# One transformer block on eight cores: grid work and small steps change places

## The chip, the cores and the metric

One Trainium2 chip, eight cores. Each core computes one of eight sequences by itself; the weights are repeated and no core talks to another. The time is that of the slowest core, in device microseconds (us). The kernel before took 95.25 us, the median of 3 runs (95.21 to 95.31).

## The reference

For x of 256 tokens by 256 features (per core), in float32:

```
h  = LN(x);  x = x + attn_a(h)      # multi-query attention (16 heads of 16, one k/v head), then an
                                    # MLP 256 -> 1024 -> 256 with gelu; LayerNorm with gain and bias
                                    # ahead of each, and a residual
h  = LN(x);  x = x + ffn(h)         # silu(h@gate*s_g) * (h@up*s_u), @down*s_d; weights as fp8 e4m3
h  = LN(x);  x = x + attn_b(h)      # one head of width 256, softmax, output projection, biases
h  = LN(x);  x = x + ffn(h)         # the same weights again
```

The three 8-bit weights (gate, up: 256x768, down: 768x256) come as float32 and have to be rounded to the fp8 grid before use.

## The kernel before, in words

Features or tokens lie on the 128 partitions, in two halves (`HALVES`, i = 0 and 1). Products are made at float32 precision from fp32r parts: a tensor is split into a rounded `hi` and a remainder `lo`, and a product is hi*hi + hi*lo + lo*hi. Usually ScalarE (ACT) copies `hi` out of PSUM and VectorE (DVE) subtracts to make `lo`.

The order is written out by hand. `ORDER` is one list of steps; every engine walks through it and issues its own part of each step, so the list is at once the order of each engine's queue. A step is `name.half` or `name.half.parts`. The names that matter here: `sm`, `mt`, `st`, `pv` are the first attention's scores, maxima, transposed scores and values; `raw` copies the attention's sums out, `ta` and `nrm` transpose and divide them, `ts` transposes them back, `wo` is the output projection; `tr2` transposes the second LayerNorm's output; `fc` and `proj` are the gelu MLP; `bn3`, `var3`, `ln3`, `tr3` are the LayerNorm ahead of the first gated MLP; `gu` and `down` are that MLP, `sc3`, `res3` its scale and residual; `bn4` to `tr4` the next LayerNorm; `vw`, `g`, `cq`, `sb`, `pt`, `out` the second attention; `gv` and `dv` the second gated MLP. `wvo`, `tw`, `mqk` combine weights and biases of the second attention ahead of it: `wvo` parts 0 and 1 are a weight product, part 2 the bias row and most bias vectors, part 3 one more bias vector (`z`, eight products of one column). `warm.n` are products of zeros on TensorE (PE) whose result nobody reads; `WARM` gives bank and number.

Weight work is hung onto steps by tables, and each engine does its entries at the end of the named step: `ACT_PREP`, `DVE_PREP`, `POOL_PREP`. Rounding an 8-bit weight goes in two chunks (0 and 1, each 128x768): on DVE `m` takes the exponent bits into a bf16 buffer (L734), `g` makes the rounding grid of it (L739), `s` subtracts the grid from the weight (L743); then `b` is a DMA issued by POOL that adds the grid back in place (L465); then `c` scales to the 8-bit values, on POOL (`c`, L461) or on ACT as two passes (L533 and L536). gate and down share one grid buffer, up has its own. `wfc` gets its `lo` by an adding DMA from POOL's queue too (L441), in two transfers.

A PSUM bank is refilled only when its last reader is done: `emptied` waits on `last_read` of the fill before in that bank, and does not wait if that fill was a `warm`. For a `tr` step the last reader is DVE's `lo` (`split_lo`). ACT loads a function table ahead of need by a one-column activation at the steps in `NEXT_TABLE` (L670).

Of the kernel before, what the change touches and what calls it, by code (L numbers as in the profile page):

```python
# [29 lines left out]
KT = H // P  # L30
# [29 lines left out]
    fc.0 proj.0 mqk.0 bn3.0 var3.0 bn3.1 var3.1 ln3.0 ln3.1 tr3.0 tr3.1 wvo.0.3  # L60
    gu.0 down.0 sc3.0 res3.0 bn4.0 sc3.1 res3.1 var4.0 bn4.1 var4.1 ln4.0 ln4.1 wvo.0.2 warm.8 tr4.0 warm.9 tr4.1 vw.0
# [8 lines left out]
WARM = {0: (0, 10), 1: (2, 4), 8: (7, 2), 9: (5, 2),  # L70
# [37 lines left out]
def build(nc, x, columns, rows, wq, wkv, wo, wfc, wproj, w_qk_t, w_v, w_out_t, gate_w, up_w, down_w, out):  # L108
    ctx = ExitStack()
    with ctx:  # L110
# [416 lines left out]
        def _(act):  # L527
# [29 lines left out]
            for (step, i), parts in ITEMS:  # L557
# [85 lines left out]
                if step == "wvo" and parts == [3]:  # L643

                    act.wait_ge(*done(("wvo", 0), 3))
                    act.activation(shift[:, KT + 1:2 * KT + 1], bank("wvo", 0, 3)[:, 0:KT], ACT.Copy)\
                        .then_inc(z_raw_ok, 1)
# [49 lines left out]
        def _(dve):  # L697
# [13 lines left out]
            def prepare(part):  # L711
# [6 lines left out]
                if name == "wproj":  # L718
                    whole, hi, lo = (chunk(t, n, CHUNKS[name]) for t in (raw[name], *w[name]))
                    if stage == "h":  # L720
                        dve.wait_ge(loaded[name], 16)
                        dve.tensor_copy(hi, whole).then_inc(wproj_hi_dve, 1)
                    else:
                        dve.wait_ge(*((w_hi_ok[name], n + 1) if n < 3 else (wproj_hi_dve, 1)))
                        dve.tensor_tensor(lo, whole, hi.bitcast(F32), ALU.subtract).then_inc(ready[name], 1)
# [244 lines left out]
        def _(pe):  # L970
# [51 lines left out]
            for (step, i), parts in ITEMS:  # L1022
# [155 lines left out]
                if step == "wvo":  # L1178
# [5 lines left out]
                    for r in parts:  # L1184
# [5 lines left out]
                        else:  # L1190
                            o, b = bank(step, i, r), col["bqkvb"]
                            if r == 2:
                                accumulate([(o[:, 0:H], b[:, 2 * KT + k:2 * KT + k + 1].broadcast_to([P, P]),
                                             raw["wout"][:, k, :]) for k in range(KT)])
                            for t in range(KT):
                                c = slice(P * t, P * t + P)
                                if r == 2:
                                    accumulate([(o[:, H + t:H + t + 1], wqk[:, KT + k, c], b[:, k:k + 1])
                                                for k in range(KT)])
                                else:  # L1200
                                    ins = accumulate([(o[:, t:t + 1], wqk[:, k, c], b[:, KT + k:KT + k + 1])
                                                      for k in range(KT)])
                            if r == 2:
                                ins = accumulate([(o[:, H + KT:H + KT + 1], b[:, k:k + 1].broadcast_to([P, P]),
                                                   b[:, KT + k:KT + k + 1]) for k in range(KT)])
# [186 lines left out]
```

## Time and profile before

| | |
|---|---|
| median of 3 runs | 95.25 us |
| profiled execution | 94.98 us; span of its slowest core (core 2) 93.3 us |
| spans of the 8 cores | 91.5 to 93.3 us, granted TensorE clock 0.994 to 1.000 |
| PE busy | 81.3 us (87% of the span) |
| DVE busy | 71.2 us (76%) |
| ACT busy | 59.7 us (64%) |
| POOL busy | 34.2 us (37%) |
| DMA | 10.93 MB moved |
| a table load of ACT (four in all) | 1.28 us each |

How to read it: the shares are averages over stages with different limits. Times in the rows are microseconds from the start of the span of core 2. The chain of waits is followed back from the last instruction; where it names an engine, the end of the kernel hung on that engine's work at that time. In a timeline, consecutive like instructions are merged (x2), and the bracket at the end is the idle time just before and what ended it. "128x768" is partitions by elements.

### The profile page before, as it was taken

The page shows a single profiled execution, that of the slowest core. Times are in us where ns is not written, and L with a number is a line of the kernel's source. Part 1 is how long each engine was busy: PE and PEld are TensorE (multiplying, and loading weights), DVE is VectorE, ACT ScalarE, POOL GpSimd, SP SyncE. Part 2 cuts the span into 40 slices and gives each one's busy share as a digit, 9 for nine tenths or more (in the row PEclk, how much of TensorE's full clock was granted, in tenths as well). Part 3 has the DMA queues.
Part 4 walks back from the last instruction along what each step waited for, and adds up shares of the span by engine and source line. Part 5 has one row for each costly group of instructions (what it writes and reads, how often), then busy time and mean ns, then how long its engine had stood idle before and what let it go on. Part 6 is the DMA issues. An engine that isn't in the chain of part 4 may idle for free.

```text
span 93.3 us, 1691 instructions; the slowest of 8 cores (91.5 to 93.3 us)
## 1 busy us (share of the span) xinstructions
PE 81.3 (87%) x551; PEld 63.8 (68%) x551; DVE 71.2 (76%) x176; ACT 59.7 (64%) x125; POOL 34.2 (37%) x57
## 2 busy tenths in 40 slices
PE   5987998938899989599999999959979989999960
PEld 1334885724432778299999789949859865699950
DVE  5889758964968658798999899996854879539860
ACT  5407656099999787939999598883036283359500
POOL 6590596406386649103006553430405303000000
PEclk9999999999999999999999999999999999999999
DMA  1999899999993999601501506700000000000002
GB/s 33 155 145 185 273 314 349 253 243 287 343 376 117 195 259 232 109 7 47 121 0 40 129 0 167 175 5 0 0 0 0 0 7 0 0 4 7 0 20 93
DMA packets 6681, 10.93 MB, mean 117 GB/s; under 512 B 784, under 2 KB 4112, under 8 KB 6672
## 3 DMA queue, kind: packets, MB, share of 16 engines
q1 hardware_dynamic: 5120, 7.15, 27.4%
q0 software_dynamic: 1552, 3.67, 18.2%
q8 instruction: 5, 0.08, 0.3%
q14 instruction: 4, 0.03, 0.1%
HBM read 6.88 MB, written 0.26 MB: 77 GB/s over the span
## 4 chain that ended last, share of the span: by engine, by line
PE 50%; DMA 20%; ACT 11%; DVE 9%; SPq 3%; issue 3%; POOL 2%
PE bank L973 36%; DMA wfc_raw<-in_wfc 15%; PE bank L1029 4%; DMA down_raw<-grid 4%; PE bank L1160 3%; SPq L396 3%; PE bank L1142 3%; ACT probs L623 2%; DVE down_raw L743 2%; PE bank L1051 2%; ACT qst L618 1%; ACT wqk L629 1%; ACT in_full L572 1%; ACT wproj_hi L541 1%; POOL down_8bit L461 1%
## 5 line engine op out<-in xcount | busy, mean ns | idle before, releaser
L1029 PE MATMUL bank<-zeros_b 128*128 128x512 bf16 x33 | 10.4, 456 | 1.0 <-DVE zeros_b L749 1.0
L872 DVE TENSOR_REDUCE m<-bank 128x2 f32<-128x512 f32 (+1 forms) x12 | 7.6, 684 | 3.3 <-PE bank L1116 3.2
L478 POOL TENSOR_TENSOR rstd<-mv,neg_half 128x1 f32<-128x1 f32 x8 | 4.7, 582 | 10.3 <-DVE mv L780 10.1
L1142 PE MATMUL bank<-qst,kst 128*128 128x512 f32 x12 | 5.0, 469 | 2.4 <-ACT qst L618 1.9
L919 DVE SCALAR_TENSOR_TENSOR wfc_raw<-bank,columns,wproj_raw 128x256 f32<-128x256 f32 x12 | 5.6, 480 | 1.9 <-PE bank L973 1.6
L676 ACT ACTIVATE wproj_raw<-bank,columns 128x256 f32<-128x256 f32 x12 | 5.6, 471 | 1.8 <-PE bank L973 1.7
L623 ACT ACTIVATE probs<-bank 128x512 f32<-128x512 f32 x12 | 6.6, 598 | 0.3 <-PE bank L1142 0.2
L1029 PEld LDWEIGHTS bank<-zeros_b 128*128 128x128 bf16 x33 | 3.5, 114 | 4.7 <-issue 2.2
L973 PE MATMUL bank<-down_8bit,mid_hi 128*128 128x256 f32 x24 | 5.7, 289 | 1.0 <-POOL down_8bit L461 1.0
L519 POOL TENSOR_SCALAR_AFFINE_SELECT probs<-probs 128x512 f32<-128x512 f32 x6 | 4.3, 744 | 5.8 <-ACT probs L623 5.8
L684 ACT ACTIVATE mid_hi<-wfc_raw 128x256 fp32r<-128x256 f32 x12 | 5.0, 413 | 1.7 <-DVE wfc_raw L919 1.7
L465 POOL DMA_DIRECT2D up_raw<-grid_up x2 | 1.8, 881 | 10.9 <-DVE up_raw L743 10.9
L924 DVE TENSOR_TENSOR qst<-wfc_raw,mid_hi 128x256 fp32r<-128x256 f32 x12 | 5.5, 461 | 0.3
L973 PE MATMUL bank<-down_8bit,qst 128*128 128x256 f32 x24 | 5.5, 283 | 0.0
L973 PEld LDWEIGHTS bank<-down_8bit,mid_hi 128*128 128x128 f32 x24 | 4.3, 188 | 1.3 <-POOL down_8bit L461 1.2
L670 ACT ACT_TABLE_LOAD x4 | 5.1, 1283 | 0.1
L1142 PEld LDWEIGHTS bank<-qst,kst 128*128 128x128 f32 x12 | 2.1, 191 | 4.4 <-issue 4.0
L973 PE MATMUL bank<-in_hi,gate_8bit 128*128 128x256 f32 x24 | 5.1, 293 | 0.0
L973 PE MATMUL bank<-in_lo,gate_8bit 128*128 128x256 f32 x24 | 4.9, 284 | 0.2 <-DVE in_lo L831 0.2
L973 PE MATMUL bank<-in_hi,wfc_hi 128*128 128x256 f32 x16 | 4.0, 285 | 1.0 <-DVE in_hi L811 1.0
L973 PE MATMUL bank<-in_lo,up_8bit 128*128 128x256 f32 x24 | 4.8, 281 | 0.0
L973 PE MATMUL bank<-in_hi,up_8bit 128*128 128x256 f32 x24 | 4.8, 279 | 0.0
(236 smaller groups left out, 268.1 us busy)
## 6 DMA issues: line engine op xcount, KB each, us to landing
wfc_raw<-in_wfc SPq DMA_DIRECT2D x1, 1024.0 KB, 14.4
wproj_raw<-in_wproj SPq DMA_DIRECT2D x1, 1024.0 KB, 18.3
wfc_lo<-wfc_raw POOLq DMA_DIRECT2D x2, 512.0 KB, 5.9
gate_raw<-in_gate_w SPq DMA_DIRECT2D x1, 768.0 KB, 11.2
up_raw<-in_up_w SPq DMA_DIRECT2D x1, 768.0 KB, 16.1
down_raw<-in_down_w SPq DMA_DIRECT2D x1, 768.0 KB, 10.9
gate_raw<-grid POOLq DMA_DIRECT2D x2, 384.0 KB, 6.3
up_raw<-grid_up POOLq DMA_DIRECT2D x2, 384.0 KB, 3.4
```

The source lines that it names most:

```text
L478: pool.tensor_tensor(rstd[:, i, c:c + 1], v, neg_half[:, :], ALU.pow).then_inc(rstd_ok[i], 1)
L519: pool.affine_select(out=blocks(probs[i][:, r, :], 4), in_=blocks(probs[i][:, r, :], 4), compare_op=ALU.is_ge, fill=0.0, base=0, pattern=[ ...
L623: act.activation(probs[i][:, r, :], bank(step, i, r)[:, :], ACT.Exp, scale=HD ** -0.5)\
L670: act.activation(scratch[:, :], ident[:, 0:1], NEXT_TABLE[key])
L676: act.activation(silu[:, S * t:S * t + S], bank(step, i, 2 * t)[:, 0:S], ACT.Silu, scale=col["gate_scale"][:, t:t + 1]).then_inc(silu_ok, 1)
L684: act.activation(mid_hi[:, t - 1, :], full[:, S * t - S:S * t], ACT.Copy).then_inc(fuse_hi, 1)
L872: dve.reduce_max(dst, src, axis=AX_X).then_inc(max_ok[i], 1)
L919: dve.scalar_tensor_tensor(out=full[:, f], in0=bank(step, i, 2 * t + 1)[:, 0:S], scalar=col["up_scale"][:, t:t + 1], in1=silu[:, f], op0=A ...
L924: dve.tensor_tensor(mid_lo[:, t - 1, :], full[:, S * t - S:S * t], mid_hi[:, t - 1, :].bitcast(F32), ALU.subtract).then_inc(fuse_lo, 1)
L973: ins = pe.matmul(o, sta, mov, start=(first and n == 0), stop=(last and n == len(products) - 1))
L1029: pe.matmul(bank(step, i)[:, :], zeros_b[:, :], zeros_b[:, :].unsqueeze(1).broadcast_to([P, 4, P]), start=True, stop=True)
L1142: ins = pe.matmul(b[:, :], keys, qst[:, 4 * g:4 * g + 4, tokens(min(i, 1))], start=True, stop=not masked)
```

## The change

- In `DVE_PREP`, gate's `m1` and `g1` move from `raw.0` up to `mt.2`; up's `m0`, `g0`, `s0` move to `raw.0` (they stood at `ln2.1` and `tr2.1`); up's chunk 1 moves to `tr2.1`; `wproj.l0` to `l3` follow one slot later each; down's work moves forward: `m0` and `g0` into `fc`, `m1` and `g1` to the end of `fc`, `s0` to `var3.0`, `s1` to `ln3.1`.
- In `POOL_PREP`, up's first adding DMA moves to `raw.1`, ahead of the second wfc transfer; up's `c1` moves from `var3.1` to `fc.0`.
- wproj's fourth `hi` moves from DVE to ACT (`tr2.1`).
- On ACT, the `hi` of `wvo` moves from before `tr2` to behind `tr2.1`, the `hi` of `mqk` behind `tr3.1`; the Silu table load moves from `tr3.1` to `proj.0`.
- `wvo` part 3 goes into part 2: its eight products are issued after `down` and not before `gu`; the copy of the bias vectors (`shift`) becomes one, behind `tr4.1`, and DVE's two small operations on `z` move from `down` to behind `tr4.1`.
- `warm.8` goes; `warm.9` (two products) stands behind `tr4.1` in bank 7, and not between `tr4.0` and `tr4.1` in bank 5.

```diff
-    fc.0 proj.0 mqk.0 bn3.0 var3.0 bn3.1 var3.1 ln3.0 ln3.1 tr3.0 tr3.1 wvo.0.3
-    gu.0 down.0 ... ln4.0 ln4.1 wvo.0.2 warm.8 tr4.0 warm.9 tr4.1 vw.0
+    fc.0 proj.0 mqk.0 bn3.0 var3.0 bn3.1 var3.1 ln3.0 ln3.1 tr3.0 tr3.1
+    gu.0 down.0 ... ln4.0 ln4.1 wvo.0.2 tr4.0 tr4.1 warm.9 vw.0
...
-WARM = {0: (0, 10), 1: (2, 4), 8: (7, 2), 9: (5, 2),
+WARM = {0: (0, 10), 1: (2, 4), 9: (7, 2),
...
-            "raw.1": ["wfc3"], "tw.0": ["wproj0", "wproj1"], "tr2.1": ["wproj2"], "fc.0": ["gate0", "gate1", "up0"]}
+            "raw.1": ["wfc3"], "tw.0": ["wproj0", "wproj1"], "tr2.1": ["wproj2", "wproj3"],
+            "fc.0": ["gate0", "gate1", "up0"]}
-DVE_PREP = {"var1.1": ["wkv"], "tr1.1": ["wq"], "sm.2": ["gate.m0", "gate.g0"], "mt.2": ["gate.s0"],
-            "raw.0": ["gate.m1", "gate.g1", "gate.s1"], "ln2.1": ["up.m0"],
-            "tr2.1": ["up.g0", "wproj.l0", "up.s0", "wproj.l1"], "fc.0.0": ["wproj.l2"],
-            "fc.0.1": ["wproj.h3", "wproj.l3"], "fc.0.2": ["up.m1", "up.g1"], "fc.0.3": ["up.s1"],
-            "var3.0": ["down.m0", "down.g0"], "ln3.1": ["down.s0"], "tr3.1": ["down.m1", "down.g1", "down.s1"]}
+DVE_PREP = {"var1.1": ["wkv"], "tr1.1": ["wq"], "sm.2": ["gate.m0", "gate.g0"],
+            "mt.2": ["gate.s0", "gate.m1", "gate.g1"], "raw.0": ["gate.s1", "up.m0", "up.g0", "up.s0"],
+            "tr2.1": ["up.m1", "up.g1", "up.s1", "wproj.l0"], "fc.0.0": ["wproj.l1"], "fc.0.1": ["wproj.l2"],
+            "fc.0.2": ["wproj.l3", "down.m0"], "fc.0.3": ["down.g0"], "fc.0": ["down.m1", "down.g1"],
+            "var3.0": ["down.s0"], "ln3.1": ["down.s1"]}
...
-POOL_PREP = {"vp.0": ["wo0"], "st.1": ["wfc0", "gate.b0"], "raw.1": ["gate.b1", "wfc1"],
-             "fc.0": ["up.b0", "up.b1"], "var3.1": ["up.c1", "down.b0"], "tr3.1": ["down.b1", "down.c0", "down.c1"]}
+POOL_PREP = {"vp.0": ["wo0"], "st.1": ["wfc0", "gate.b0"], "raw.1": ["gate.b1", "up.b0", "wfc1"],
+             "fc.0": ["up.b1", "up.c1"], "var3.1": ["down.b0"], "tr3.1": ["down.b1", "down.c0", "down.c1"]}
...
-        NEXT_TABLE = {("ts", 1): ACT.Gelu_apprx_tanh, ("tr3", 1): ACT.Silu, ...}
+        NEXT_TABLE = {("ts", 1): ACT.Gelu_apprx_tanh, ("proj", 0): ACT.Silu, ...}
...
-                if step == "mqk":
+                if key == ("tr3", 1):
-                    act.wait_ge(*done(key))
-                    act.activation(flat(w["mqk"][0]), bank(step, i)[:, :], ACT.Copy).then_inc(mqk_hi_ok, 1)
-                if step == "wvo" and parts == [1]:
+                    act.wait_ge(*done(("mqk", 0)))
+                    act.activation(flat(w["mqk"][0]), bank("mqk", 0)[:, :], ACT.Copy).then_inc(mqk_hi_ok, 1)
+                if key == ("tr2", 1):
...
-                if step == "wvo" and parts == [2]:
+                if key == ("tr4", 1):
                     act.wait_ge(*done(("wvo", 0), 2))
-                    act.activation(shift[:, 0:KT + 1], bank("wvo", 0, 2)[:, H:H + KT + 1], ACT.Copy)\
-                        .then_inc(shift_ok, 1)
...
+                    act.activation(shift[:, :], bank("wvo", 0, 2)[:, H:H + 2 * KT + 1], ACT.Copy).then_inc(shift_ok, 1)
...
-                if key == ("down", 0):
-                    dve.wait_ge(z_raw_ok, 1)
+                if key == ("tr4", 1):
+                    dve.wait_ge(shift_ok, 1)
                     z = shift[:, KT + 1:2 * KT + 1]
...
+                                accumulate([(o[:, H + KT + 1 + t:H + KT + 2 + t], wqk[:, k, c],
+                                             b[:, KT + k:KT + k + 1]) for k in range(KT)])
```

## Rows read from the trace of the kernel before

**Rows 1.** Chain of waits of the slowest core, in order: start us, us, what.
```profile
37.77 0.49 ACT wvo_hi L637
...
39.86 11.62 PE bank L973 x96
...
57.64 3.97 DMA down_raw<-grid
...
62.57 4.59 PE bank L973 x35
67.16 0.45 PE bank L1029 x2
...
67.90 0.43 PE bank L1029 x2
...
69.12 3.98 PE bank L973 x32
...
81.15 8.99 PE bank L973 x72
```

**Rows 2.** Timeline, attention's end: start, us, engine, line, operation, [idle before it].
```profile
23.95 0.64 POOL L519 TENSOR_SCALAR_AFFINE_SELECT probs<-probs 128x512 f32<-128x512 f32 x1 [0.38 <-ACT probs L623]
...
24.11 0.70 DVE L739 TENSOR_SCALAR grid<-grid 128x768 bf16<-128x768 bf16 x1
...
25.64 0.96 DVE L743 TENSOR_TENSOR gate_raw<-gate_raw,grid 128x768 f32<-128x768 f32 x1
...
25.82 1.28 POOL L519 TENSOR_SCALAR_AFFINE_SELECT probs<-probs 128x512 f32<-128x512 f32 x1 [1.23 <-ACT probs L623]
...
27.53 0.69 DVE L857 COPY att_raw<-bank 128x512 f32<-128x512 f32 x1 [0.93 <-PE bank L1160]
...
28.14 0.55 DVE L734 TENSOR_SCALAR grid<-gate_raw 128x768 int16<-128x768 int16 x1
28.72 0.36 DVE L739 TENSOR_SCALAR grid<-grid 128x768 bf16<-128x768 bf16 x1
29.11 0.96 DVE L743 TENSOR_TENSOR gate_raw<-gate_raw,grid 128x768 f32<-128x768 f32 x1
...
31.09 0.26 DVE L878 RECIPROCAL rden<-bank 128x16 f32<-128x16 f32 x1 [1.01 <-PE bank L1168]
...
32.20 0.49 DVE L881 TENSOR_TENSOR wq_raw<-bank,rden 128x128 f32<-128x128 f32 x2
...
32.49 1.19 POOL L441 DMA_DIRECT2D wfc_lo<-wfc_raw  x1 [0.75 <-ACT wfc_lo L546]
...
33.52 0.36 PE L973 MATMUL bank<-wo_hi,ao_hi 128*128 128x256 f32 x1 [0.34 <-ACT ao_hi L593]
```

**Rows 3.** Landing of the two wfc_lo transfers; DMA share in one stretch (before last).
```profile
DMA to landing us min/median/max: 4.9/5.9/6.9
...
44.00:45.00 1.00, 1.00 (x10) 1.00 (x10) 0.81 (x2) 1.00 (x3) 0.00 (x0) 1.00 1.08 267
```

**Rows 4.** Timeline around the first MLP of the gated kind.
```profile
53.03 0.83 POOL L461 TENSOR_SCALAR up_8bit<-up_raw 128x768 fp32r<-128x768 f32 x1 [0.22 <-DMA up_raw<-grid_up]
...
53.31 1.35 DVE L743 TENSOR_TENSOR down_raw<-down_raw,grid 128x768 f32<-128x768 f32 x1
...
55.47 0.47 PE L973 MATMUL bank<-in_lo,gate_8bit 128*128 128x256 f32 x2 [0.22 <-DVE in_lo L831]
...
62.57 0.39 PE L973 MATMUL bank<-down_8bit,mid_hi 128*128 128x256 f32 x1 [0.98 <-POOL down_8bit L461]
```

**Rows 5.** Timeline behind it, and the same stage's start in the second MLP.
```profile
64.90 1.03 PE L973 MATMUL bank<-wout_raw,columns 128*128 128x256 f32 x4
...
65.77 0.95 PE L973 MATMUL bank<-columns,wqk 128*128 128x1 f32 x8
...
68.36 0.42 DVE L831 TENSOR_TENSOR in_lo<-bank,in_hi 128x256 fp32r<-128x256 f32 x1 [0.37 <-ACT in_hi L593]
...
81.62 0.40 PE L973 MATMUL bank<-in_lo,gate_8bit 128*128 128x256 f32 x2
```

More of the change, by code:

```diff
@@ L59 @@
     wo.0 bn2.0 wo.1 tw.0 var2.0 bn2.1 var2.1 ln2.0 ln2.1 sum.0 wvo.0.1 tr2.0 tr2.1 sum.1
-    fc.0 proj.0 mqk.0 bn3.0 var3.0 bn3.1 var3.1 ln3.0 ln3.1 tr3.0 tr3.1 wvo.0.3
-    gu.0 down.0 sc3.0 res3.0 bn4.0 sc3.1 res3.1 var4.0 bn4.1 var4.1 ln4.0 ln4.1 wvo.0.2 warm.8 tr4.0 warm.9 tr4.1 vw.0
+    fc.0 proj.0 mqk.0 bn3.0 var3.0 bn3.1 var3.1 ln3.0 ln3.1 tr3.0 tr3.1
+    gu.0 down.0 sc3.0 res3.0 bn4.0 sc3.1 res3.1 var4.0 bn4.1 var4.1 ln4.0 ln4.1 wvo.0.2 tr4.0 tr4.1 warm.9 vw.0
     g.0 cq.0 cq.1 sb.0 sb.1 vw.1 pt.0 pt.1 out.0 bn5.0 out.1 var5.0 bn5.1 var5.1 ln5.0 ln5.1 warm.11 tr5.0 warm.12
@@ L81 @@
         ("wo", 0): 3, ("wo", 1): 4, ("tr2", 0): 7, ("tr2", 1): (5, 2), ("fc", 0): (0, 1, 2, 7), ("proj", 0): (4, 3),
-        ("tw", 0): (0, 1), ("mqk", 0): 6, ("wvo", 0): (6, 6, 1, 2), ("tr3", 0): 7, ("tr3", 1): 5, ("gu", 0): FFN_BANKS, ("down", 0): (4, 6),
+        ("tw", 0): (0, 1), ("mqk", 0): 6, ("wvo", 0): (6, 6, 1), ("tr3", 0): 7, ("tr3", 1): 5, ("gu", 0): FFN_BANKS, ("down", 0): (4, 6),
         ("tr4", 0): 7, ("tr4", 1): 5, ("g", 0): (2, 3), ("cq", 0): 6, ("cq", 1): 4, ("vw", 0): 0, ("vw", 1): 1,
@@ L309, in build @@
         FFN = {"gu": 0, "gv": MT_FF}
-        NEXT_TABLE = {("ts", 1): ACT.Gelu_apprx_tanh, ("tr3", 1): ACT.Silu, ("down", 0): ACT.Exp, ("out", 0): ACT.Silu}
+        NEXT_TABLE = {("ts", 1): ACT.Gelu_apprx_tanh, ("proj", 0): ACT.Silu, ("down", 0): ACT.Exp, ("out", 0): ACT.Silu}
         def last_read(step, i, r):
@@ L329, in last_read @@
             if step == "wvo":
-                return (wvo_ok, wvo_ok, bvo_ok, z_raw_ok)[r], 1
+                return (wvo_ok, wvo_ok, bvo_ok)[r], 1
             if step == "tw":
@@ L629, in _ @@
                         act.activation(chunk(wqk, r), bank("tw", 0, r)[:, :], ACT.Copy).then_inc(wqk_ok, 1)
-                if step == "mqk":
-                    act.wait_ge(*done(key))
-                    act.activation(flat(w["mqk"][0]), bank(step, i)[:, :], ACT.Copy).then_inc(mqk_hi_ok, 1)
-                if step == "wvo" and parts == [1]:
-                    act.wait_ge(*done(key, 1))
-                    act.activation(flat(wvo_hi), bank(step, i)[:, :], ACT.Copy).then_inc(wvo_hi_ok, 1)
-                if step == "wvo" and parts == [2]:
-                    act.wait_ge(*done(("wvo", 0), 2))
-                    act.activation(shift[:, 0:KT + 1], bank("wvo", 0, 2)[:, H:H + KT + 1], ACT.Copy)\
-                        .then_inc(shift_ok, 1)
[L643 to L647, printed above, removed]
+                if key == ("tr3", 1):
+                    act.wait_ge(*done(("mqk", 0)))
+                    act.activation(flat(w["mqk"][0]), bank("mqk", 0)[:, :], ACT.Copy).then_inc(mqk_hi_ok, 1)
+                if key == ("tr2", 1):
+                    act.wait_ge(*done(("wvo", 0), 1))
+                    act.activation(flat(wvo_hi), bank("wvo", 0)[:, :], ACT.Copy).then_inc(wvo_hi_ok, 1)
+                if key == ("tr4", 1):
+                    act.wait_ge(*done(("wvo", 0), 2))
+                    act.activation(shift[:, :], bank("wvo", 0, 2)[:, H:H + 2 * KT + 1], ACT.Copy).then_inc(shift_ok, 1)
                 if key == ("vw", 0):
@@ L719, in prepare @@
                     whole, hi, lo = (chunk(t, n, CHUNKS[name]) for t in (raw[name], *w[name]))
[L720 to L725, printed above, removed]
+                    dve.wait_ge(w_hi_ok[name], n + 1)
+                    dve.tensor_tensor(lo, whole, hi.bitcast(F32), ALU.subtract).then_inc(ready[name], 1)
                     return
@@ L1191, in _ @@
                             o, b = bank(step, i, r), col["bqkvb"]
-                            if r == 2:
-                                accumulate([(o[:, 0:H], b[:, 2 * KT + k:2 * KT + k + 1].broadcast_to([P, P]),
-                                             raw["wout"][:, k, :]) for k in range(KT)])
+                            accumulate([(o[:, 0:H], b[:, 2 * KT + k:2 * KT + k + 1].broadcast_to([P, P]),
+                                         raw["wout"][:, k, :]) for k in range(KT)])
                             for t in range(KT):
                                 c = slice(P * t, P * t + P)
[L1197 to L1205, printed above, removed]
+                                accumulate([(o[:, H + t:H + t + 1], wqk[:, KT + k, c], b[:, k:k + 1])
+                                            for k in range(KT)])
+                                accumulate([(o[:, H + KT + 1 + t:H + KT + 2 + t], wqk[:, k, c],
+                                             b[:, KT + k:KT + k + 1]) for k in range(KT)])
+                            ins = accumulate([(o[:, H + KT:H + KT + 1], b[:, k:k + 1].broadcast_to([P, P]),
+                                               b[:, KT + k:KT + k + 1]) for k in range(KT)])
                         ins.then_inc(pe_done[0], 1)
```

3 lines of the change are left out of this document (1 added, 2 removed).

## The prediction, made before the changed kernel was timed

> **What bounds the kernel now.** I read the cores' spans and clocks first: all eight cores run the same pattern at full clock, so one core's chain stands for all. Then I read the chain of waits of the slowest core, in order of time. Read it for what ends last in each stage. In the gelu MLP it is PE alone: 96 products in one piece of 11.62 us, 0.121 each, from 39.86 on [rows 1]. Just ahead of it ACT makes the `hi` of `wvo` for 0.49 us, although only a much later step needs that [rows 1]. In the first gated MLP it is no longer PE: the end hangs on down's second adding DMA (3.97 us), POOL's conversion behind it, and only then on PE, which had stood still for 0.98 us [rows 1, 4]. In the second gated MLP the same work is one piece of PE, 8.99 us [rows 1]. Between `down` and `vw` come the filler products, 0.45 and 0.43 us [rows 1]. So the change touches four places where the end of the kernel does hang on something that can be moved. The timelines of these places give the slack.
>
> **The change part by part** (times of core 2; minus is a gain).
>
> *1. End of the attention (`mt.2`, `raw.0`).* DVE gets one more chunk here: up's m, g and s, 0.55, 0.36 and 0.96 us, and has 1.02 us idle to take it, from 30.07 (29.11 + 0.96) to 31.09 [rows 2]. Start to start m takes 0.58, g 0.39 and s about 0.9, the copy 0.61. If nothing else happens: gate's m1 and g1 fit between 26.60 and 27.53, and behind the copy the queue is s1, m0, g0, s0 = 0.9 + 0.58 + 0.39 + 0.9 = 2.77 from 28.14, so 30.91: before 31.09. Cost 0. But m1 and g1 now run while POOL clears the masked probabilities. There the rows show interference both ways: g took 0.70 at 24.11 beside a clearing of 0.64, against 0.36 alone; and the clearing at 25.82 took 1.28 instead of 0.64 beside gate's s0 [rows 2]. So I put them one behind the other: s0 ends 26.60; the first clearing ran to 27.10 (25.82 + 1.28); m1 to 27.65; the second clearing to 28.29; g1 to 28.65; copy 29.26; s1 30.16; m0 30.74; g0 31.13; s0 32.03. `nrm` is 0.94 late, and the second half's normalised heads end at 33.63, not 32.69 (32.20 + 0.49) [rows 2]. `ts.1` stands ahead of `wo.0` in PE's queue, its two transposes cost 0.29 (67.61 to 67.90, between two rows of the chain [rows 1]), so `wo.0` starts at 33.92 and not at 33.52 [rows 2]: +0.4. The bounds are 0 and +0.4; I take +0.4, since m1 and g1 fall into the very time of the clearing where both rows of interference are. Queued behind on POOL: up's first adding DMA waits for s0 until 32.0, and the second wfc transfer stands behind it.
>
> By the Trainium skill (SBUF — State Buffer, Who interferes with whom) a VectorE instruction in a two-port mode, or with two SBUF inputs against a GpSimd instruction that reads SBUF, takes a port that GpSimd needs, and the second one blocks in full. The pair 0.70 and 0.36 and the pair 1.28 and 0.64 agree. With that rule step 1 is +0.4, without it 0.
>
> *The transfer.* An adding DMA of an 8-bit chunk fills the DMA engines for about 1.5 us (share 1.08 in its first full microsecond [rows 3], and about 0.4 behind it). wfc's transfers take 4.9 to 6.9 us to land [rows 3]; the second was issued at 32.49 [rows 2], so it lands by 39.4; 0.8 later issue and 1.5 of traffic ahead give 41.7 at worst. PE wants it after 24 products: 39.8 + 24 x 0.121 = 42.7. Cost 0, with 1.0 of cover; beyond that it costs one for one.
>
> *2. `tr2`.* The `hi` of `wvo` leaves ACT's queue ahead of `tr2`: -0.49 at most, 0 at least if the transposes of the second half end last. These cannot be much earlier than ACT wants them now; I take -0.45. Behind `tr2.1` ACT gets it plus the fourth wproj `hi`, some 0.6 each, in the 1.4 us in which it waits for the first fc products; nobody is late. The whole PE piece moves by this. Inside it DVE's new order keeps each `lo` at least 0.8 us ahead of the product that wants it (chunk c of wproj is made in slot c-1; PE reaches it 2 to 3 us later), and four entries of down (m0, g0, m1, g1) take the slots of up's chunk 1: 0.
>
> *3. `bn3` to `tr3`.* down's s0 (0.96) now stands between the two halves' statistics. DVE reaches `bn3.1` at about 51.1 to 51.3 where PE is ready for it at 51.03 (39.86 + 11.62 - 0.45 [rows 1]): cost 0 to +0.2, I leave it out. Behind `ln3.1` an s took 1.35 us at 53.31, beside POOL's conversion of up (0.83 at 53.03) [rows 4]; this conversion goes to `fc`, so s1 takes 0.96 as at 29.11 [rows 2]: -0.39 for `in_lo`, on which the first low products of `gu` waited (55.47, 0.22 idle [rows 4]). Bounds 0 and -0.39, I take -0.39. The Silu table load (1.28, the table of the profile above) goes behind ACT's six weight passes and ends at about 53.1, where `tr3.0`'s `hi` is due: it would cost only what it ends later than that. Here it no longer stands ahead of the first silu.
>
> *4. `gu` and `down`.* m, g and s of down's chunk 1 (about 2.0 us of DVE ahead of its first product with silu) are gone. Both chunks of down are early: s1 ends about 53.8, its DMA lands 3.97 later at 57.9, converted by 59.0 (c0 and c1 some 0.84 each); `down` starts at about 60. So the 0.98 us of standing still goes [rows 4]. What is late next is the last `lo` of the product, as in the second gated MLP: from its first low product (81.62 [rows 5]) to its end (81.15 + 8.99 = 90.14 [rows 1]) it took 8.52, while the first took 9.43 from 55.47 [rows 4] to the start of `wvo`'s part 2 at 64.90 [rows 5]. The difference is 0.91, or 1.08 if the last product's end is counted like for like (it ends 0.17 behind the next start). The first has one DVE operation more (0.7), inside the slack. I take -1.0; bounds -1.1 and 0 (if another input is late by as much).
>
> *5. `wvo` part 2 to `vw`.* Eight one-column products come in: eight took 0.95 with the last one's drain [rows 5], 0.81 start to start. `warm.8` (0.45) goes. So `tr4.0` starts 0.36 later against the end of `down`; `warm.9` (0.43) no longer stands between, so `tr4.1` ends 0.81 - 0.45 - 0.43 = 0.07 earlier; the last `in_hi` is where it was. But `warm.9` now stands ahead of `vw` and in bank 7, whose last fill is `tr4.0`: it waits for that half's `in_lo`, which DVE began at 68.36 [rows 5] and would now end at 68.36 + 0.36 + 0.42 = 69.14. Then its two products, 0.43: `vw` starts at 69.6 against 69.12 [rows 1]: +0.5. Queued behind the waiting products on PE are `vw`, `g`, `cq` and `sb`, the piece of 3.98 us [rows 1], and on its end everything hangs. Bounds +0.4 and +0.6. The small `shift` and `z` operations run beside `vw` on ACT and DVE: 0. The removed eight products ahead of `gu` stood in a wait for `in_hi`: 0.
>
> **Sum:** +0.4 - 0.45 - 0.39 - 1.0 + 0.5 = -0.94. Against the profiled execution's own 94.98 (span 93.3 and 1.7 around it) that is 94.04. The median of the runs, 95.25, lies 0.27 above the profiled execution, so I forecast 94.3.
>
> **The rivals.** (a) *The attention slot costs nothing* (m1 and g1 slip between the clearings, or the slack at `ts.1` takes it): -1.34, so 93.9. For it: the slack before `wo.0` swallows up to 0.5 us of DVE's lateness; against: the two pairs of durations. (b) *The standing still is only replaced*: in `down` another input is late, say the last `lo` or the second chunk of down because its DMA queues behind, and about 0.7 of the 1.39 of steps 3 and 4 is not seen: 95.0. Against it is the second MLP's unbroken piece. (c) *Slower*: all DVE grid operations in `raw.0` run at their slow lengths, because POOL issues its DMAs just then (three of them from 28.7 on): m 0.70 (as I reckon from g's worst, 0.70 at 24.11), g 0.70, s 1.35 twice [rows 2, 4] add 0.15 + 0.34 + 0.39 + 0.39 = 1.27, one for one on PE now that the slack is gone: 94.3 + 1.27 = 95.6. It decides from some 0.94 more of lateness at `nrm` than the forecast's 0.94. Against it: g (0.36 at 28.72) and s (0.96 at 29.11) ran at full speed beside just such issues [rows 2]. (d) The wfc transfer lands after 42.7: as reckoned above it would need 1.0 more than the worst bound; slower only beyond 43.6.
>
> **How the numbers follow.** Forecast 0.5, its own range 94.0 to 94.6 (the bounds of steps 3 and 5). (a) 0.24, (b) 0.12, (c) 0.09, (d) 0.05, half of that slower. What a measurement can tell here from no change is 0.2%, or 0.19 us. Faster: forecast, (a) and most of (b), 0.83; same: the rest of (b) and a part of (d), 0.06; slower: (c) and the rest of (d), 0.11. The range from 93.5 to 95.0 leaves out (c), (d) and a little below (a).
>
> **What would show it.** Step 1: the first reciprocal of `nrm` and `wo.0`'s start relative to the first clearing, and the lengths of m1 and g1. Step 2: no `wvo_hi` in the chain, the 96-product piece 0.45 earlier against `wo.0`. Step 3: the s behind `ln3.1` at 0.96. Step 4: no idle time of PE at down_8bit, 8.5 us from the first low product to the end of `down`. Step 5: idle time of PE before two zero products that DVE's `in_lo` ends, directly ahead of `vw`. The prediction is wrong if PE waits inside the 96 products, if it still waits for down_8bit, or if `vw` follows `in_hi` at once.

## The result and the profile after

The changed kernel takes 95.64 us (median of 20 runs, 94.8 to 96.94); the kernel before took 95.14 us beside it (median of 20 runs). The ratio is 1.0051, with a 95% interval from 1.0028 to 1.0074: slower. The prediction said 94.3 us, range 93.5 to 95.0, and gave "slower" 0.11. Its time, its range and its sign are all wrong. The profiled execution took 95.17 us itself. Medians and counts of cores in this document are over all runs, the ratios over the fast runs alone (neither die over 1% longer than the other at a lower clock, and at most 1.5% above the fastest run of the kernel), and a count in brackets is that of the fast runs.

The cores come first. This is the view of spans and granted clocks of the changed kernel:

```profile
core 0: 93.4 us, clock 0.982
...
core 3: 90.9 us, clock 1.000
...
core 5: 90.8 us, clock 1.000
```

Six cores have the 0.982 of core 0 (spans 92.4 to 93.4), two are at full clock. Before, all eight were at 0.994 or above. The page's row of the granted clock, in 40 slices of core 0, says where:

```profile
PEclk9999999999999999999999999999858999999999
```

The three low slices (0.8, 0.5 and 0.8) lie between 65.4 and 72.4 us. The views of whole microseconds narrow it down; the columns are the same as in [rows 3], and the clock is the third number from the end. Core 0:

```profile
67.00:68.00 1.00, 0.48 (x3) 0.21 (x3) 0.93 (x4) 0.34 (x3) 0.00 (x0) 0.61 0.00 0
68.00:69.00 1.00, 1.00 (x6) 0.91 (x5) 0.06 (x1) 0.00 (x0) 0.00 (x0) 0.50 0.00 0
69.00:70.00 1.00, 1.00 (x6) 1.00 (x6) 0.00 (x0) 0.13 (x1) 0.00 (x0) 0.50 0.00 0
70.00:71.00 1.00, 1.00 (x8) 1.00 (x7) 0.42 (x1) 0.53 (x2) 0.30 (x1) 0.69 0.00 0
```

The clock is at 0.50, the lower of its two levels (1.2 of 2.4 GHz), while PE is fully busy with 6 matmuls in a microsecond. Core 3, whose clock stays at 1.00, does 11 in the same stretch of work:

```profile
67.00:68.00 1.00, 1.00 (x11) 1.00 (x10) 0.00 (x0) 0.33 (x2) 0.00 (x0) 1.00 0.00 0
```

By the Trainium skill (TensorE: Matmul & The Clock Gate, Part 1) a gate lets only a part of the clock's pulses through to the array, half of them in the idle state, and the choice goes by how busy the engine has been. The rows agree with the level, 0.50. That PE had been little used can't be seen from its busy time: it stood still for 0.72 us of the 4.37 before its first long zero product (63.15 to 67.52, next rows), and core 3, whose clock stayed up, stood still for the same 0.72. What PE did just before is in its timeline on core 0:

```profile
63.15 1.03 PE L963 MATMUL bank<-wout_raw,columns 128*128 128x256 f32 x4
64.02 1.84 PE L963 MATMUL bank<-columns,wqk 128*128 128x1 f32 x16
65.72 0.58 PE L963 MATMUL bank<-columns 128*128 128x1 f32 x4
66.17 0.63 PE L1041 MATMUL bank<-ident,hn 128*128 128x128 f32 x4
67.52 1.04 PE L1019 MATMUL bank<-zeros_b 128*128 128x512 bf16 x2 [0.72 <-DVE in_lo L821]
```

Before, `wvo`'s part 2 had 8 of these one-column products with `wqk` and not 16, and zero products stood behind them and between the two pairs of transposes [rows 1, 5]. Now 20 one-column products stand in one piece (2.15 us from 64.02 to 66.17), then four transposes, then 0.72 us of nothing, and `warm.9` comes behind that. On core 3 the last line reads 0.60:

```profile
66.31 0.60 PE L1019 MATMUL bank<-zeros_b 128*128 128x512 bf16 x2 [0.72 <-DVE in_lo L821]
```

The chain of waits of core 0, for [rows 1]:

```profile
45.71 1.31 DVE wproj_lo L715
...
54.09 12.22 PE bank L963 x96
66.30 0.29 PE bank L1041 x2
66.62 0.39 ACT in_hi L593
67.03 0.44 DVE in_lo L821
67.47 0.05 issue
67.52 1.04 PE bank L1019 x2
68.55 4.74 PE bank L963 x32
...
81.33 8.99 PE bank L963 x72
```

`gu`, `down` and the start of `wvo`'s part 2 are now one piece (96 products from 54.09 to 66.30, no DMA and no POOL in it), as forecast. `vw`'s piece takes 4.74 us where it took 3.98, and on core 3 3.75. The 96 products of the gelu MLP are still one piece of PE (39.00 to 50.61 on core 0, with no idle time inside), but they no longer stand in the chain: it runs there by ACT and then by DVE to `bn3.1`, because DVE comes late behind them.

**Stage by stage** (start to start, read from the timelines of all cores; us). "first clearing" is POOL's clearing that began at 25.82 before [rows 2]; "low" is a core whose clock fell.

| stage | predicted step | before | after, full clock | after, low |
|---|---|---|---|---|
| first clearing to `wo.0` | 1: +0.4 | 7.70 | 7.74 | 7.74 |
| `wo.0` to `fc` | 2: -0.45 | 6.34 | 5.92 | 5.92 |
| `fc` to `gu`'s first product | 3 | 14.68 | 15.09 | 15.09 |
| from there to its first low product | 3: together -0.39 | 0.92 to 0.97 | 0.62 | 0.62 |
| from there to `wvo` part 2 | 4: -1.0 | 9.43; 9.86 on four cores | 8.44 | 8.44 |
| `wvo` part 2 to `tr4` | 5 | 2.56 | 3.01 | 3.01 |
| `tr4` to `vw`'s first product | 5: together +0.5 | 1.65 | 1.60 | 1.60 to 1.83 |
| `vw` to `pt` | 5 | 5.53 | 5.65 | 6.84 to 7.17 |
| `pt` to the end | none | 16.41 | 16.42 | 16.42 |
| sum | -0.94 | 65.23; 65.71 | 64.48 | 65.9 to 66.0 |

So at full clock the change is a gain of 0.75 us (1.2 against the four cores that took 9.86), and a core whose clock falls gives 1.5 back. Over all the runs, 120 of 160 cores (90 of 120) had a mean clock below 0.99; of the kernel before it was 7 of 184 (1 of 160) on the chip of the first experiments. The mean spans of the changed kernel's cores are 93.0 (low) and 91.4 (full), 1.6 apart. The time is that of the slowest of eight cores, so one low core is enough: each of the 20 runs has one, and in each of them the slowest core is a low one.

### The profile page after: what moved, and what is told of

Read it like the earlier page. It is cut to its first block, busy times and chain, and to the rows that moved or that the text cites. A ratio compares the mean times of both kernels' runs of the same rounds, so it can differ in the third digit from the quotient of the medians.

```text
span 93.4 us, 1686 instructions; the slowest of 8 cores (90.8 to 93.4 us)
## 1 busy us (share of the span) xinstructions
PE 82.5 (88%) x549; PEld 64.6 (69%) x549; DVE 71.1 (76%) x175; ACT 60.2 (64%) x125; POOL 35.0 (37%) x57
## 4 chain that ended last, share of the span: by engine, by line
PE 42%; DVE 18%; DMA 15%; ACT 15%; SPq 3%; issue 3%; POOL 1%
PE bank L963 33%; DMA wfc_raw<-in_wfc 15%; PE bank L1019 5%; SPq L396 3%; ACT wfc_raw L656 3%; ACT probs L623 2%; PE bank L1041 2%; DVE grid L724 2%; ACT mid_hi L660 2%; DVE gate_raw L733 2%; DVE grid L729 1%; DVE wproj_lo L715 1%; ACT qst L618 1%; ACT in_full L572 1%; ACT wqk L629 1%
## 5 line engine op out<-in xcount | busy, mean ns | idle before, releaser
L593 ACT ACTIVATE in_hi<-bank 128x256 fp32r<-128x256 f32 x6 | 2.2, 383 | 6.6 <-PE bank L1041 6.6
L914 DVE TENSOR_TENSOR qst<-wfc_raw,mid_hi 128x256 fp32r<-128x256 f32 x12 | 5.0, 417 | 0.3 <-ACT mid_hi L678 0.3
```

Of the source, the lines that this page charges most:

```text
L914: dve.tensor_tensor(mid_lo[:, t - 1, :], full[:, S * t - S:S * t], mid_hi[:, t - 1, :].bitcast(F32), ALU.subtract).then_inc(fuse_lo, 1)
```

## The experiments

My theory after the result: two edits, the changed zero products and the bias vector's eight products moved behind `down`, together bring the clock's fall, and without it the change is a gain. The rivals: one of them does it alone; the idle time in front of `warm.9` does it; or the fall costs less than the order of DVE does. "Low cores" are those with a mean clock below 0.99. A mean doesn't say where the clock fell, and that can be seen on the eight cores of each profiled execution alone. In those of the changed kernel, e1, e2, e3, e4 and e8 every low core fell between `wvo`'s part 2 and the first products of `vw`; in e7 see below. In those of e6 (one low core), e9 (two) and e10 (one) it fell at 7 to 11 us, and at `vw` the clock of all eight cores was full. So a count says how many cores at most fell at `vw`. Core 0 of e10 (e1 to e10 are described below):

```profile
5.00:6.00 1.00, 0.00 (x0) 0.00 (x0) 0.73 (x6) 0.14 (x1) 0.69 (x2) 1.00 0.73 203
...
8.00:9.00 1.00, 1.00 (x4) 0.43 (x3) 0.93 (x4) 0.97 (x3) 0.06 (x1) 0.50 1.07 342
...
67.00:68.00 1.00, 0.92 (x7) 0.48 (x5) 0.28 (x1) 0.43 (x2) 0.00 (x0) 1.00 0.00 0
```

PE had done nothing from 5 to 6 us there, ahead of the fall. Kernels of one table ran on the same chip; the chip of the 20 runs above isn't on record.

**Zero products as before, products of `z` late (e1), and the other way round (e2 is the kernel before with the changed zero products).**

```diff
e1, in the changed kernel (e2 does the reverse in the kernel before):
-    ... wvo.0.2 tr4.0 tr4.1 warm.9 vw.0
+    ... wvo.0.2 warm.8 tr4.0 warm.9 tr4.1 vw.0
-WARM = {0: (0, 10), 1: (2, 4), 9: (7, 2),
+WARM = {0: (0, 10), 1: (2, 4), 8: (7, 2), 9: (5, 2),
```

> The changed kernel with the zero products as before: two (warm.8) ahead of tr4.0 and two (warm.9, bank 5) between tr4.0 and tr4.1, none behind tr4.1. Theory Z (the clock falls because the zero products no longer stand between wvo part 2 and tr4.1): granted clock 1.00 from vw to sb on all cores, vw to pt 5.53 to 5.65 us instead of 7.16; the wait for in_lo (0.7) is gone too, but warm.8 stands on the path again (0.45): about 1.3 us faster than the changed kernel, ratio to before about 0.99. Theory M (the eight one-column products moved behind down make it fall): the clock still falls, vw to pt stays near 7.16, and the time moves by less than 0.3. Theory C (the chip, not the kernel: a slow state of that profile): the kernel before on this chip shows the low clock as well.

> The kernel before with the change's zero products alone: warm.8 gone, warm.9 (two products) behind tr4.1 in bank 7, waiting for tr4.0's in_lo. Theory Z: the clock falls here as well on most cores, vw to pt 7.1, and with some 0.1 for the wait the kernel is 1.3 to 1.7 us slower than before, ratio 1.015. Theory M: the clock stays at 1.00, since the one-column products are not in front; within 0.3 us of before, ratio 1.000 to 1.003.

**No wait for `warm.9` (e3), and only the products of `z` put back (e4).**

```diff
e3:
-WARM = {0: (0, 10), 1: (2, 4), 9: (7, 2),
+WARM = {0: (0, 10), 1: (2, 4), 9: (3, 2),
e4:
-    ... tr3.0 tr3.1
+    ... tr3.0 tr3.1 wvo.0.3
+    (part 3: the eight products of z in bank 2, a copy of their own that sets z_raw_ok)
-                    dve.wait_ge(shift_ok, 1)
+                    dve.wait_ge(z_raw_ok, 1)
```

> The changed kernel with warm.9 at its new place but in bank 3, which nobody reads at that time, so it doesn't wait for in_lo and fills the idle time behind tr4.1. If the wait was the harm: tr4 to vw goes down by 0.4 to 0.5 us, the idle time of PE falls below 0.3, and the clock stays at 1.00 (vw to pt 5.6): ratio 0.985. If the clock falls for what came before tr4 (Z or M): vw to pt stays at 7.1, and only the 0.4 to 0.5 of the wait comes back, ratio 1.000.

> The changed kernel with the eight products of z back in front of gu, as a part of their own with their own copy; zero products as changed. Theory M: clock 1.00 on all cores, vw to pt 5.6, wvo part 2 to tr4 2.2 to 2.4 instead of 3.0, ratio 0.98. Theory Z: the clock still falls on most cores, vw to pt 7.1; 0.5 to 0.8 less ahead of tr4, of which the wait for the normalised rows takes back all but 0.1 to 0.4: ratio 1.000 to 1.003.

| kernel | median us | ratio to before (95% interval) | low cores | `vw` to `pt`, full and low |
|---|---|---|---|---|
| before | 95.18 | | 7 of 184 (1 of 160) | 5.53 |
| e1 | 98.43 | 1.032 (1.0243 to 1.0397) | 36 of 56 (16 of 24) | 5.53; 7.6 to 9.4 |
| e2 | 96.29 | 1.0133 (1.0074 to 1.0191) | 23 of 48 (19 of 40) | 5.65; 6.94 to 7.17 |
| e3 | 95.0 | 0.9963 (0.9922 to 1.0003) | 57 of 96 (42 of 72) | 5.57; 6.5 to 7.05 |
| e4 | 94.65 | 0.9895 (0.9852 to 0.9937) | 34 of 96 (18 of 56) | 5.65; 7.05 to 7.12 |

Each of the two edits brings the fall alone. e1, meant as a repair, is the worst kernel of all: on its low cores the clock falls earlier and stays low longer. This is core 6 of e1:

```profile
66.00:67.00 1.00, 0.43 (x4) 0.07 (x2) 0.56 (x2) 0.45 (x2) 0.00 (x0) 0.50 0.00 0
...
74.00:75.00 1.00, 1.00 (x6) 1.00 (x6) 0.75 (x3) 0.00 (x0) 0.00 (x0) 0.50 0.00 0
```

The first row shows the level already at 0.50 while PE is busy for 0.43 only, the second that it is there eight microseconds on; the low cores' spans are some 4 us longer (95.6 against 91.6). e3 takes the wait away (`tr4` to `vw` 1.25 and not 1.60) and still has 57 low cores of 96: `in_lo`'s wait is a cost of 0.35, and the fall doesn't need it. Whether it adds to it (57 of 96 against 120 of 160) isn't shown, as the chips may differ. A low core of e3, core 3, has the zero products at their long duration (1.04, not 0.60) with no idle time since the one-column products:

```profile
62.78 1.84 PE L963 MATMUL bank<-columns,wqk 128*128 128x1 f32 x16
64.48 0.58 PE L963 MATMUL bank<-columns 128*128 128x1 f32 x4
64.93 0.66 PE L1041 MATMUL bank<-ident,hn 128*128 128x128 f32 x4
65.40 1.04 PE L1019 MATMUL bank<-zeros_b 128*128 128x512 bf16 x2
```

e2 shows that the changed zero products are bad in the kernel before too, by 1.3%. None of the theories that the expectations set against each other came out alone: each had one edit as harmless, and neither is.

**Both put back (e5, run on two chips), and e5 with only `warm.8` left out (e8).**

```diff
e5 (and e5b) is e4 with:
-    ... wvo.0.2 tr4.0 tr4.1 warm.9 vw.0
+    ... wvo.0.2 warm.8 tr4.0 warm.9 tr4.1 vw.0
-WARM = {0: (0, 10), 1: (2, 4), 9: (7, 2),
+WARM = {0: (0, 10), 1: (2, 4), 8: (7, 2), 9: (5, 2),
e8 is e5 with:
-    ... wvo.0.2 warm.8 tr4.0 warm.9 tr4.1 vw.0
+    ... wvo.0.2 tr4.0 warm.9 tr4.1 vw.0
```

> The changed kernel with both things behind down as before: z's eight products ahead of gu, two zero products ahead of tr4.0 and two between tr4.0 and tr4.1. All grid work, table load and roundings as changed. Theory Z+M (the clock falls in this stage on a core by chance; each of the two edits raises the chance, 7 of 184 cores before, 120 of 160 with both): few cores below 0.99, as before; vw to pt 5.53; tr4 to vw 1.65; time 1.1 to 1.3 us below before, ratio 0.987. If instead the rest of the change (an earlier, denser gu and down) were what lowers the clock: a third or more of the cores stay low, ratio 0.995 or above.

> e5_both_back without warm.8: z's products ahead of gu, nothing ahead of tr4.0, two zero products between tr4.0 and tr4.1. Asks which half of the edit on the zero products counts. tr4.0 waits for its rows (2.56 behind wvo's start) as in e4_z_back, so no time changes but the clock. If the fill ahead of tr4.0 counts: a third of the cores low as in e4_z_back, ratio 0.990. If the fill between the halves (and no idle time ahead of vw) counts: as e5_both_back, ratio 0.987.

**The conversion of up's second chunk back behind `bn3` (e6).**

```diff
e6 is e5 with:
-             "fc.0": ["up.b1", "up.c1"], "var3.1": ["down.b0"], ...
+             "fc.0": ["up.b1"], "var3.1": ["up.c1", "down.b0"], ...
```

> e5_both_back with POOL's conversion of up's second chunk (up.c1) back at var3.1. Theory P (POOL's conversion at 45.2 made DVE's wproj lo take 1.31 us and not 0.69, and that lateness runs through down's entries to bn3.1): fc to the first gu product goes from 15.09 to 14.7, the wproj lo takes 0.69; the s behind ln3.1 takes 1.35 again, so first high to first low product goes from 0.6 to 0.9: net 0 to 0.2 us faster than e5_both_back. Rival: bn3.1 waits for down's own s0 and m1, g1 anyway: fc to gu stays above 14.9 and this kernel is 0.2 to 0.4 slower than e5_both_back.

**All 20 one-column products ahead of `gu`, with the changed zero products (e7).**

```diff
e7 is e4 with:
     part 2: only the four products with wout
     part 3, ahead of gu: all of wqk's one-column products and the sum, bank 2, one copy of shift
```

> The changed kernel (zero products as changed) with all twenty one-column products of the bias vectors ahead of gu, so that behind down only the four 256-column products of wvo part 2 are left. fc to gu costs about 1.2 to 1.5 more; wvo part 2 to tr4 is set by the normalised rows, 2.5. Theory Z+M (it is the stretch of one-column products and idle time in front of vw that lowers the clock): granted clock 1.00 on nearly all cores, vw to pt 5.6, ratio near 1.00. If the missing zero products alone do it (e4_z_back: 34 of 96 cores): a third of the cores stays low, ratio above 1.005. A fall of the clock ahead of gu instead would show there.

| kernel (second chip) | median us | ratio to before (95% interval) | low cores |
|---|---|---|---|
| before | 95.12 | | 2 of 104 (0 of 96) |
| e5 | 93.65 | 0.985 (0.9819 to 0.988) | 0 of 48 (0 of 48) |
| e8 | 94.14 | 0.9882 (0.9851 to 0.9912) | 8 of 48 (6 of 40) |
| e6 | 94.34 | 0.9916 (0.9886 to 0.9946) | 5 of 72 (1 of 64) |
| e7 | 98.07 | 1.0217 (1.0147 to 1.0287) | 35 of 48 (11 of 16) |

e5 is the change without its two edits at `tr4`, and it is 1.5% faster than before. All its stages behind `down` are again those of before (2.56, 1.65, 5.54), and its sum is 63.97 on seven cores (64.2 on core 3). With e4, e1 and the changed kernel it closes a square. The corners are from different chips (e1 and e4 from the first, e5 from the second); on the third chip, where the kernel before had 16 low cores of 136, e5 had 4 of 48 (e5b below). The square:

| low cores | `z` ahead of `gu` | `z` in part 2 |
|---|---|---|
| zero products as before | e5: 0 of 48 | e1: 36 of 56 |
| changed zero products | e4: 34 of 96 | changed kernel: 120 of 160 |

e8 says that `warm.8` counts by itself (8 of 48 without it, against 0 of 48 on the same chip; two of its eight profiled cores fell at `vw`). That is fewer than the third that was expected if it were all that counts. e7 has the long one-column stretch at another place, and the fall goes there too. Core 5 of e7, in `gu`:

```profile
55.00:56.00 1.00, 1.00 (x9) 1.00 (x8) 0.08 (x1) 0.66 (x3) 0.57 (x1) 0.79 1.03 252
56.00:57.00 1.00, 1.00 (x7) 1.00 (x6) 0.41 (x1) 1.00 (x4) 0.52 (x1) 0.50 0.07 16
```

PE is busy throughout, and the clock goes from 1.00 by way of 0.79 to 0.50. It was so on seven of the eight cores, where the kernel before has its `gu` at full clock. Three of the eight fell once more at `vw` (6.67 to 7.16 to `pt`), with no one-column product left ahead of it but with the changed zero products. The expectation of a ratio near 1.00 missed: it is 1.0217.

e6 tests step 3. The stage from `fc` to `gu` gets its old 14.68 back, 0.5 less than e5. But it loses 0.26 from the first product to the first low one (0.81 against 0.55) and 0.7 from there to `wvo`'s part 2 (9.12 against 8.41; 9.46 and 9.49 on two cores). Core 4 of e6 shows how:

```profile
52.72 1.23 DVE L739 TENSOR_TENSOR down_raw<-down_raw,grid 128x768 f32<-128x768 f32 x1
...
53.21 1.90 POOL L465 DMA_DIRECT2D down_raw<-grid  x2
...
59.80 1.04 POOL L461 TENSOR_SCALAR down_8bit<-down_raw 128x768 fp32r<-128x768 f32 x1 [1.98 <-DMA down_raw<-grid]
...
62.01 0.38 PE L969 MATMUL bank<-down_8bit,mid_hi 128*128 128x256 f32 x1 [0.26 <-ACT mid_hi L684]
```

The s of down is long beside the conversion (1.23), both adding DMAs of down are issued from 53.21 on, POOL waits 1.98 for one, and PE waits in `down` once more. I had expected e6 to be no slower than e5; it is 0.5 slower on full-clock cores (64.45 against 63.97).

**`wvo_lo` ahead, beside POOL's conversion (e9), and the one-column stretch of e1 split by two zero products (e10).**

```diff
e9 is e5 with, in DVE's loop over fc's chunks, ahead of the grid entries:
+                        if c == 2:
+                            dve.wait_ge(wvo_hi_ok, 1)
+                            dve.tensor_tensor(flat(wvo_lo), bank("wvo", 0)[:, :], flat(wvo_hi).bitcast(F32), ALU.subtract)\
+                                .then_inc(wvo_ok, 1)
     (and not behind the loop)
e10 is e1 with, behind the first eight one-column products:
+                                if t == 0:
+                                    emptied("warm", 8)
+                                    (two zero products in bank 7)
```

> e5_both_back with DVE's lo of wvo (one input in PSUM) in the slot behind fc chunk 2, ahead of wproj's last lo, so that it runs beside POOL's conversion of up's second chunk. Theory P (DVE's operation with two SBUF inputs is what waits for POOL): the wproj lo takes 0.7 to 0.9 and not 1.31, bn3.1 comes 0.4 earlier, fc to the first gu product 14.7 and not 15.18, nothing later gets worse: 0.4 to 0.5 us below e5_both_back, ratio to before 0.980. Rival (bn3.1 waits for down's own entries, m1, g1 and s0, however they lie): no change against e5_both_back. A worse case: wproj's last lo comes too late for PE and costs up to 0.5.

> e1_warm_back (all twenty one-column products behind down, zero products as before; 36 of 56 cores low) with two more zero products among the one-column products, after the first eight. If the unbroken stretch of one-column products is what lowers the clock: few cores low (under 10 of 48), vw to pt 5.53 on all others, time 94.3 to 94.6 in spite of 0.43 us more of PE. If it is the number of one-column products in the stage, broken or not: half of the cores or more stay low and the time stays at 98.

> e5_both_back once more, beside e9_wvo_lo_early on the same chip: ratio 0.985 again, every core at full clock. It is the base for e9_wvo_lo_early; if the full clock of e5_both_back was the other chip's, cores fall here.

| kernel (third chip) | median us | ratio to before (95% interval) | low cores | sum of stages |
|---|---|---|---|---|
| before | 96.56 | | 16 of 136 (7 of 96) | |
| e9 | 94.34 | 0.9762 (0.9686 to 0.9837) | 7 of 48 (4 of 32) | 63.46 |
| e5b | 95.22 | 0.9818 (0.9741 to 0.9895) | 4 of 48 (2 of 32) | 63.97 |
| e10 | 95.58 | 0.9962 (0.9909 to 1.0015) | 11 of 96 (9 of 88) | 65.1 |

On this chip the kernel before had more low cores too (16 of 136), so the shares are to be read against that. The full clock on every core that was expected of e5b didn't come: 4 of 48 were low, and none of the eight that were profiled, so it stays open where they fell. e10 still has all 20 one-column products behind `down`, only not in one piece:

```profile
64.52 0.95 PE L963 MATMUL bank<-columns,wqk 128*128 128x1 f32 x8
65.33 0.59 PE L1193 MATMUL bank<-zeros_b 128*128 128x512 bf16 x2
65.76 0.95 PE L963 MATMUL bank<-columns,wqk 128*128 128x1 f32 x8
```

It has 11 low cores of 96 where e1 had 36 of 56, and its ratio comes down from 1.032 to 0.9962. None of its eight profiled cores fell at `vw` (5.52 to 5.54 to `pt`), where four of e1's eight did. So 20 one-column products alone don't bring the fall; it matters how the stretch is filled. The two ratios are from two chips, and whether it is the split or the amount of zero products isn't told apart. The fill costs 0.35 (`wvo` part 2 to `tr4` 3.79, e1 3.44; e5 2.56), so e10 stays behind e5, and behind the 94.3 to 94.6 us that was expected of it.

e9 tests what cuts the piece of `fc`. In the changed kernel POOL's conversion of up's second chunk lies beside the low part of wproj:

```profile
44.32 0.69 DVE L715 TENSOR_TENSOR wproj_lo<-wproj_raw,wproj_hi 128x512 fp32r<-128x512 f32 x1
45.22 1.27 POOL L461 TENSOR_SCALAR up_8bit<-up_raw 128x768 fp32r<-128x768 f32 x1 [2.60 <-DMA up_raw<-grid_up]
45.71 1.31 DVE L715 TENSOR_TENSOR wproj_lo<-wproj_raw,wproj_hi 128x512 fp32r<-128x512 f32 x1
```

The same operation takes 0.69 without and 1.31 beside it. In e9 an operation with an input in PSUM is there instead, and neither it nor the next is long (core 0):

```profile
43.88 1.27 POOL L461 TENSOR_SCALAR up_8bit<-up_raw 128x768 fp32r<-128x768 f32 x1 [2.60 <-DMA up_raw<-grid_up]
44.37 0.69 DVE L905 TENSOR_TENSOR wvo_lo<-bank,wvo_hi 128x512 fp32r<-128x512 f32 x1
44.97 0.71 DVE L721 TENSOR_TENSOR wproj_lo<-wproj_raw,wproj_hi 128x512 fp32r<-128x512 f32 x1
```

By the Trainium skill (SBUF — State Buffer, Who interferes with whom) a VectorE instruction with two SBUF inputs contends with a GpSimd instruction that reads SBUF, and one with at most one SBUF input, outside the two-port modes, does not; 1.31 with two and 0.69 with one agree. `fc` to `gu` is then 14.67 on seven of the eight cores: the 0.5 us of step 3 are back, and by its stages e9 is the fastest kernel (63.46 against e5b's 63.97), 2.4% below the one before. The times of e9 and e5b alone don't separate the two, as their intervals overlap. On core 1 it came out as 15.19; there down's m0 met the conversion instead (1.20 and not 0.55).

## Why the prediction was wrong, step by step

**The sign: no step held the clock.** This is where the prediction failed. Step 5 counted the durations of PE's instructions (eight one-column products in, two pairs of zero products out or elsewhere) at full clock, as if the zero products did nothing but take time. What they did, with the one-column products elsewhere, was keep PE's clock: with both edits put back e5 had 0 of 48 low cores (4 of 48 on the third chip, where the kernel before had 16 of 136), with both made it was 120 of 160. The fall costs 1.5 us on a core that it meets, more than the whole gain of 0.75 there, and none of the rivals (a) to (d) spoke of it. Rival (c), 95.6, ended on the measured time by luck, with another mechanism: the s of `raw.0` that it wanted at 1.35 took 0.96 (30.37 in the chain of core 0).

**Step 1 (+0.4) was too pessimistic: +0.04.** The two long operations are there (DVE on core 0):

```profile
26.05 0.99 DVE L724 TENSOR_SCALAR grid<-gate_raw 128x768 int16<-128x768 int16 x1
27.07 0.67 DVE L729 TENSOR_SCALAR grid<-grid 128x768 bf16<-128x768 bf16 x1
...
31.25 0.25 DVE L868 RECIPROCAL rden<-bank 128x16 f32<-128x16 f32 x1
```

m1 took 0.99 and g1 0.67, so the mechanism was right, and `nrm` was 0.64 late (5.91 us behind the first clearing, before 5.27), not 0.94. The prediction's own slack ahead of `wo.0`, 0.94 - 0.40 = 0.54, takes nearly all of it: 0.10 would be left, 0.04 was measured. So the time came out as in rival (a), and the term that failed is the lateness, 0.3 too large.

**Step 2 (-0.45) was right: -0.42.**

**Step 3 (-0.39) was wrong in sign: +0.10.** It had two terms. "s1 at 0.96 and not 1.35" held: the s behind `ln3.1` took 0.95 at 52.94, and the first low product came 0.31 sooner behind the first. But the step, and step 2 with it, put DVE's new order inside `fc` at nothing because each `lo` was 0.8 us ahead. POOL's conversion did not vanish with its move, it met a low part of wproj there (the 1.31 above), and the lateness ran by way of down's m0 and g0, `wvo_lo`, m1, g1 and s0 to `bn3.1`:

```profile
50.33 0.91 DVE L733 TENSOR_TENSOR down_raw<-down_raw,grid 128x768 f32<-128x768 f32 x1
51.15 0.43 DVE L766 BATCH_NORM_STATS2 bnst<-bank 128x6 f32<-128x256 f32 x1
```

PE was ready for that at 50.62, DVE got there at 51.15: 0.5 late, where I had allowed 0.2 and left it out. e9 gets the 0.5 back by changing what stands beside the conversion, e6 by moving the conversion, at another price.

**Step 4 (-1.0) was right: -0.99.** On the four cores on which the stage took 9.86 before it was -1.42. The prediction let core 2's chain stand for all eight, and for this stage it stands for four. PE does not wait for down_8bit, so rival (b) did not occur.

**Step 5 (+0.5) was right in what it priced: +0.52 at full clock.** +0.45, -0.05 and +0.12 over its three stages. `vw` starts 0.40 later, at the lower of its bounds; the 0.12 came inside `vw`'s piece, which it had at nothing. Two zero products stood ahead of `vw` behind 0.72 of idle time that DVE's `in_lo` ended, as named. e3 without the wait has 0.35 less. What it lacked is the first point.

**The transfer** cost nothing, as forecast: PE waits for no `wfc` product.

Sum at full clock: +0.04 - 0.42 + 0.10 - 0.99 + 0.52 = -0.75, against -0.94. Two errors, of 0.36 and 0.49, nearly cancelled, which is luck; against the 94.98 of the profiled execution before this would have been 94.2. The forecast's own range, 94.0 to 94.6, was too narrow for the bounds that it names: those of steps 3 and 5 (0.39 up, 0.1 either way) reach to 94.8. On a low core +1.5 comes on top, and the slowest core is a low one in all 20 runs: +0.75, or +0.3 against the cores that took 9.86, and measured +0.5 (95.64 against 95.14).

What stays open: why a low clock meets one core and not the next in the same execution. The traces tell when a core fell, but everything that is compared here is a share of cores, and no edit decides whether a given core falls. Nor was it tried whether e9's order with e10's split would spare `warm.8`.

## What to carry to other kernels

Products of zeros, and the order of short products around them, are part of the clock and not only of the time line: before removing or moving a fill, look at what the engine does in the stretch between two dense pieces, and after it look at every core's granted clock, in many executions, and at the place in the span where it fell. A contention that is moved away from one place is to be looked up at its new place, above all when a conversion on POOL meets a DVE operation with two SBUF inputs; an operation that reads PSUM can stand there for nothing. And a mean over cores hides such a cost where the slowest of eight sets the time: if the cores fell independently, e8's 8 of 48 would meet about three runs in four (1 - (40/48)^8 = 0.77); it was five of its six.

## What the runs showed of the hardware

- TensorE's granted clock fell to 0.50 on cores that were fully busy: in e7's `gu`, behind 20 one-column products (2.15 us, without zero products), and on core 3 of e3 behind the same 20 and four transposes. On core 0 of the changed kernel PE stood idle for 0.72 us behind them. It came back by itself: 1.5 us of loss in the changed kernel, some 4 in e1, whose low stretch reaches past 74 us.
- It differs from core to core within an execution: 120 of 160 low cores in the changed kernel, 0 of 48 and 4 of 48 in e5, 7 of 184, 2 of 104 and 16 of 136 for the kernel before on three chips.
- With two zero products within the stretch (0.59 us) there were 11 low cores of 96 (e10, third chip) and not e1's 36 of 56 (first chip), and none of the eight profiled ones fell there.
- An idle time of 0.56 us before `vw` (e5) left the clock alone, and cutting the changed kernel's 0.72 us of idle time to 0.19 (e3) did not spare it.
- A DVE subtraction of 128x512 with both inputs in SBUF took 0.69 alone and 1.31 beside a POOL conversion; with one input in PSUM it took 0.69 beside it.
- A low stretch can lie at another place, too: at 7 to 11 us in e6, e9 and e10, on one or two cores each.
